# Two edge layers as steps between the last tiles of a dense layer, and a third in the same block

## What was changed

The stages conv_edges, painn_edges and mlp_edges are gone, and the classes ConvEdges, PainnEdges and MlpEdges do their work inside the block of node_layers. Of the dense layer's 79 x 8 slots (a slot is three matmuls of one tile), the conv steps take every sixth from slot 340 on, and the painn steps, in three parts of two slots each, those from slot 480 to 637. On every engine the steps stand in program order between the dense tiles' own instructions. The dense layer now uses two accumulator buffers, since the third and the two buffers of the attention sums go to the steps. The rounded half hi of conv and mlp sums is made by ACT in place of DVE, masks of equal keys are kept from the earlier layers for conv and from painn for mlp, roots are Ln and Exp with one ACT table set loaded at the start, tables of indices stay in SBUF, and mlp's weights replace fc's once the last dense tile is done. Semaphores of both attention layers are shared, without a change of order. The core of the diff:

```diff
+    X1_MACROS = ENDS // 2
+    CONV_W, PAINN_W = 12 * KC, 20 * KC
+    PACE = 6
+    CONV = (ENDS + 2) * KC + 4
+    PAINN = CONV + PACE * (ET + 3) + 2
+    SIDE_END = PAINN + PACE * (ET + 6) + 1
+    def conv_step(g):
+        n, r = divmod(g - CONV, PACE)
+        return n - 2 if r == 0 and 0 <= n < ET + 4 else None
+    def painn_part(g):
+        n, r = divmod(g - PAINN, PACE)
+        return (n - 3, r // 2) if r % 2 == 0 and 0 <= n <= ET + 6 else (None, None)
...
+class ConvEdges:
...
+    def sum_edges(self, pe, t):
+        h = self.hold
+        pe.wait_ge(self.weighed, t + 1)
+        pe.wait_ge(self.x_in[t % 4], 32 * (t // 4 + 1))
+        if t:
+            pe.wait_ge(self.carried, t)
+            pe.wait_ge(self.sums_out, t)
+        pe.matmul(h.sum_ps, h.weighted[t % 2][:, :], h.x_src[t % self.ROWS], start=True, stop=True).then_inc(self.summed, 1)
...
+    def turn(self, pe, t):
+        h = self.hold
+        pe.wait_ge(self.sums_out, t + 1)
+        if t:
+            pe.wait_ge(self.lo_done, t)
+        for k in range(self.KC):
+            last = pe.transpose(h.t_ps[:, k * P:(k + 1) * P], h.sums[:, k * P:(k + 1) * P], h.ident[:, :])
+        last.then_inc(self.turned, 1)
...
+    def product(self, pe, t):
+        h = self.hold
+        pe.wait_ge(self.lo_done, t + 1)
+        if t == 0:
+            pe.wait_ge(self.w_lo_done, self.KC)
+        if t >= 2:
+            pe.wait_ge(self.z_done, t - 1)
+        out = h.y_ps[t % 2]
+        for k in range(self.KC):
+            pe.matmul(out, h.t_hi[:, k, :], h.w_hi[:, k, :], start=(k == 0), stop=False)
+            pe.matmul(out, h.t_hi[:, k, :], h.w_lo[:, k, :], start=False, stop=False)
+            last = pe.matmul(out, h.t_lo[:, k, :], h.w_hi[:, k, :], start=False, stop=(k == self.KC - 1))
+        last.then_inc(self.multiplied, 1)
...
+    def round_sums(self, act, t):
+        h = self.hold
+        act.wait_ge(self.turned, t + 1)
+        if t:
+            act.wait_ge(self.multiplied, t)
+        act.activation(h.t_hi[:, :, :].rearrange("p k c -> p (k c)"), h.t_ps, ACT.Copy).then_inc(self.hi_done, 1)
...
+    def split_sums(self, dve, t):
+        h = self.hold
+        dve.wait_ge(self.hi_done, t + 1)
+        dve.tensor_tensor(h.t_lo[:, :, :].rearrange("p k c -> p (k c)"), h.t_ps,
+                          h.t_hi[:, :, :].rearrange("p k c -> p (k c)").bitcast(F32), ALU.subtract).then_inc(self.lo_done, 1)
...
+class PainnEdges:
...
+    def turn_sums(self, pe, t):
+        h, f = self.hold, self.F
+        pe.wait_ge(self.sums_out, t + 1)
+        pe.wait_ge(self.xt_out, min(t + 2, ET))
+        pe.transpose(h.turn_ps[:, 0:P], h.psums[:, 0:4 * f], h.ident[:, :])
+        for c in range(3):
+            last = pe.transpose(h.turn_ps[0:2 * f, (1 + c) * P:(2 + c) * P], h.psums[:, (4 + 2 * c) * f:(6 + 2 * c) * f],
+                                h.ident[:, :])
+        last.then_inc(self.sums_turned, 1)
...
+    def out_one(self, pe, t):
+        h, f = self.hold, self.F
+        if t == 0:
+            pe.wait_ge(self.w_scaled, 2)
+        pe.wait_ge(self.st_out, 2 * t + 2)
+        if t:
+            pe.wait_ge(self.o1_out, t)
+        pe.matmul(h.o1_ps[:, 0:P], h.o1s[:, :], h.sums_t[:, 0, :], start=True, stop=True)
+        pe.matmul(h.o1_ps[:, P:4 * P], h.o1v[:, :], h.sums_t[0:2 * f, 1:4, :], start=True, stop=True).then_inc(self.o1_done, 1)
...
+    def copy_sums_t(self, act, t):
+        h, f = self.hold, self.F
+        act.wait_ge(self.sums_turned, t + 1)
+        if t:
+            act.wait_ge(self.o1_done, t)
+        act.activation(h.sums_t[:, 0, :], h.turn_ps[:, 0:P], ACT.Copy).then_inc(self.st_out, 1)
+        act.activation(h.sums_t[0:2 * f, 1:4, :].rearrange("p c e -> p (c e)"), h.turn_ps[0:2 * f, P:4 * P],
+                       ACT.Copy).then_inc(self.st_out, 1)
...
+class MlpEdges:
...
+    def round_pair(self, act, t):
+        h = self.hold
+        if t >= 2:
+            act.wait_ge(self.multiplied, t - 1)
+        for n in range(2):
+            ks = slice(n * self.KC // 2, (n + 1) * self.KC // 2)
+            act.wait_ge(self.turned, 2 * t + n + 1)
+            act.activation(h.t_hi[t % 2][:, ks, :].rearrange("p k c -> p (k c)"), h.t_ps[n], ACT.Copy).then_inc(self.hi_done, 1)
...
+        c.w_raw, c.mask, c.tabs, c.ident, c.index = fc_raw, e.mask, tabs, ident, e.index
+        c.sum_ps, c.t_ps = e.sum_ps[:, 0:512], e.sum_ps[:, 512:1024]
+        c.y_ps = [e.misc_ps[:, :], h_ps[2][:, :]]
...
+        p.turn_ps, p.o1_ps, p.o2_ps = e.sum_ps[:, 0:512], e.misc_ps[:, :], h_ps[2][:, :]
+        p.feat_ps, p.psum_ps = e.sum_ps[:, 512:512 + 4 * F], e.sum_ps[:, 512 + 4 * F:512 + 14 * F]
...
+                def beside(g):
+                    if g == CONV - 4:
+                        for s in range(2):
+                            pool.wait_ge(x1_stored[s], x1_landed(GM + X1_MACROS - 2 + (s + GM + X1_MACROS) % 2))
+                        for t in range(3):
+                            conv.gather(pool, t)
+                    n = conv_step(g)
+                    if n is not None:
+                        if n == 2:
+                            for m in (GM + X1_MACROS - 2, GM + X1_MACROS - 1):
+                                pool.wait_ge(y_stored[m % 2], res_landed(m))
+                        if 0 <= n - 2 < ET:
+                            conv.scatter(pool, n - 2)
+                        if n + 5 < ET:
+                            conv.gather(pool, n + 5)
+                    n, part = painn_part(g)
+                    if part == 0:
+                        if n == -3:
+                            for s in range(2):
+                                pool.wait_ge(conv.x2_stored[s], 8 * ET)
+                            painn.gather(pool, -4)
+                        if n < ET:
+                            painn.gather(pool, n)
...
                 for s in range(2):
+                    pool.wait_ge(painn.stored[s], 16 * ET)
+                    pool.wait_ge(conv.y_scattered[s], 8 * ET)
                     pool.wait_ge(y_stored[s], res_landed(MACROS - 2 + s))
+                for t in range(2):
+                    mlp.gather(pool, t)
+                for n in range(-2, ET + 1):
+                    if n + 4 < ET:
+                        mlp.gather(pool, n + 4)
+                    if n >= 1:
+                        mlp.scatter(pool, n - 1)
+                for s in range(2):
...
-                    if 3 <= h < GH + 3:
+                    if 3 <= h < GH:
                         pe.wait_ge(evac_done, h - 2)
-                    elif h >= GH + 3:
-                        pe.wait_ge(summed, h - 2 - GH)
...
+                def normed_products(u):
+                    h = GH + u
+                    m, j, _ = halves_of[h]
+                    if h == first_half[m]:
+                        pe.wait_ge(lo_done, FILLS * (m + 1))
+                    if u < 2:
+                        pe.wait_ge(evac_done, GH - 1 + u)
+                    else:
+                        pe.wait_ge(summed, u - 1)
+                    out = h_ps[u % 2][:, :]
+                    for k in range(KC):
+                        if u == 0:
+                            pe.wait_ge(fc_lo_done, k + 1)
+                        xh = x_hi[m % 2][:, k, j * P:(j + 1) * P]
+                        xl = x_lo[m % 2][:, k, j * P:(j + 1) * P]
+                        pe.matmul(out, xh, fc_hi[:, k, :], start=(k == 0), stop=False)
+                        pe.matmul(out, xh, fc_lo[:, k, :], start=False, stop=False)
+                        last = pe.matmul(out, xl, fc_hi[:, k, :], start=False, stop=(k == KC - 1))
+                        if k == KC - 1:
+                            last.then_inc(tile_done, 1)
+                        for after, f in fills(h):
+                            if k == after:
+                                fill(m + 1, f)
+                        beside(KC * u + k)
+                def beside(g):
+                    n = conv_step(g)
+                    if n is not None:
+                        if 0 <= n < ET:
+                            conv.product(pe, n)
+                        if 0 <= n + 1 < ET:
+                            conv.turn(pe, n + 1)
+                        if 0 <= n + 2 < ET:
+                            conv.sum_edges(pe, n + 2)
+                    n, part = painn_part(g)
+                    if part == 0:
+                        if 0 <= n < ET:
+                            painn.turn_sums(pe, n)
+                        if 0 <= n - 2 < ET:
+                            painn.out_two(pe, n - 2)
+                        if 0 <= n < ET:
+                            painn.out_one(pe, n)
+                        if 0 <= n + 2 < ET:
+                            painn.turn_x(pe, n + 2)
+                    if part == 1 and 0 <= n + 1 < ET:
+                        painn.sum_edges(pe, n + 1)
+                    if part == 2 and 0 <= n + 2 < ET:
+                        painn.features(pe, n + 2)
...
+                for u in range(TILES):
```

(279 more changed lines are left out.)

1690 lines of the change are left out of this document (643 added, 1047 removed).

## The computation

```python
x = _layernorm(x + _L0_gnn_ref(...))   # two attention layers, then h @ Wfc + bfc on all nodes
x = _layernorm(x + _L1_gnn_ref(...))   # relu(segment_sum((h @ weight)[src] * edge_weight, dst))
x = _layernorm(x + _L2_gnn_ref(...))   # scalars and vectors: features, messages, segment_sum, two products
x = _layernorm(x + _L3_gnn_ref(...))   # relu([x[src], x[dst]] @ W.T + b), segment_sum over src
```

## Where the time went without the edit

| | before |
|---|---|
| time, median of 3 runs | 2831.24 us (2824.75 to 2838.4) |
| the profiled execution: time, span | 2823.99 us, 2822.0 us |
| granted TensorE clock, mean of the span | 0.909 |
| busy share: PE, DVE, ACT, POOL | 85%, 57%, 38%, 36% |
| moved over DMA | 397.10 MB, mean 141 GB/s |

### One profiled run, no edit

One profiled execution on the slowest core, in us unless ns is written; L12 is line 12 of the kernel. 1 busy time (PEld: TensorE's weight loads), 2 busy tenths in 40 slices (PEclk: granted clock), 3 DMA queues, 4 the chain that ended last, 5 costly groups with the idle time before them and its releaser, 6 DMA issues. The chain is left out here.

```text
span 2822.0 us, 34902 instructions
## 1 busy us (share of the span) xinstructions
PE 2406.8 (85%) x10787; PEld 1901.1 (67%) x10787; DVE 1619.8 (57%) x4787; ACT 1072.4 (38%) x1998; POOL 1029.8 (36%) x999
## 2 busy tenths in 40 slices
PE   6958682996899989889899999999999948586597
PEld 5747571775688867668678887887888835364465
DVE  7736460673466833334336663888888849255465
ACT  5921110221156622112125553565544425254143
POOL 1063237006222244540522220556555544451232
PEclk9978795898999999889999999999999979686799
DMA  5323250533257722222226764566544356443432
GB/s 185 135 71 109 84 174 24 165 138 114 85 178 253 247 87 64 80 67 88 67 80 216 254 222 142 189 192 202 201 165 161 128 163 208 146 129 118 133 95 69
DMA packets 176570, 397.10 MB, mean 141 GB/s; under 512 B 52087, under 2 KB 78494, under 8 KB 175486
## 3 DMA queue, kind: packets, MB, share of 16 engines
q0 software_dynamic: 65424, 184.83, 21.7%
q1 hardware_dynamic: 111002, 210.52, 20.8%
HBM read 224.84 MB, written 170.42 MB: 140 GB/s over the span
## 5 line engine op out<-in xcount | busy, mean ns | idle before, releaser
L1518 PE MATMUL g_h_ps<-held_w_hi,g_x_hi 128*128 128x512 f32 x1264 | 521.7, 413 | 22.7 <-issue 19.7
L1520 PE MATMUL g_h_ps<-held_w_hi,g_x_lo 128*128 128x512 f32 x1264 | 504.1, 399 | 23.7 <-issue 23.2
L1519 PE MATMUL g_h_ps<-held_w_lo,g_x_hi 128*128 128x512 f32 x1264 | 502.8, 398 | 17.5 <-issue 16.4
L1554 ACT ACTIVATE g_act_t<-g_t_ps,g_b_col 128x256 f32<-128x256 f32 (+1 forms) x640 | 261.3, 468 | 587.8 <-PE g_t_ps L1492 428.6
L591 DVE CUSTOM_DVE_ANT_0 g_prod<-g_h_sb,g_a_rows 128x256 f32<-128x256 f32 x632 | 224.6, 421 | 255.2 <-ACT g_h_sb L489 188.3
L1640 DVE CAST g_x_hi<-g_act_t 128x512 fp32r<-128x512 f32 (+1 forms) x320 | 164.5, 514 | 292.3 <-ACT g_act_t L1554 242.0
L420 PE MATMUL g_h_ps<-g_w_hi,g_x_hi 128*128 128x512 f32 x616 | 251.0, 407 | 90.8 <-issue 43.2
L1520 PEld LDWEIGHTS g_h_ps<-held_w_hi,g_x_lo 128*128 128x128 f32 x1264 | 242.2, 192 | 82.6 <-issue 30.2
L1518 PEld LDWEIGHTS g_h_ps<-held_w_hi,g_x_hi 128*128 128x128 f32 x1264 | 242.7, 192 | 73.7 <-issue 27.8
L1519 PEld LDWEIGHTS g_h_ps<-held_w_lo,g_x_hi 128*128 128x128 f32 x1264 | 243.3, 192 | 70.0 <-issue 26.7
L421 PE MATMUL g_h_ps<-g_w_lo,g_x_hi 128*128 128x512 f32 x616 | 249.2, 405 | 27.7 <-issue 27.6
(11 more groups left out here) (395 smaller groups left out, 4357.6 us busy)
## 6 DMA issues: line engine op xcount, KB each, us to landing
h<-g_h_sb SPq DMA_DIRECT2D x158, 512.0 KB
g_x_in<-h SPq DMA_DIRECT2D x59, 512.0 KB
g_x_in<-in_dram SPq DMA_DIRECT2D x40, 512.0 KB
h<-g_rows_own SPq DMA_DIRECT2D x40, 512.0 KB
x<-fc_x SPq DMA_DIRECT2D x20, 512.0 KB
x<-conv_x SPq DMA_DIRECT2D x20, 512.0 KB
x<-painn_normed SPq DMA_DIRECT2D x20, 512.0 KB
g_w_raw<-in_dram SPq DMA_DIRECT2D x12, 512.0 KB, 4.5
```

The lines of the kernel that those rows point to most:

```text
L1518: pe.matmul(out, xh, wh, start=(k == 0), stop=False)
L1519: pe.matmul(out, xh, wl, start=False, stop=False)
L1520: last = pe.matmul(out, xl, wh, start=False, stop=(k == KC - 1))
L1554: last = act.activation(act_t[:, k, 0:width], t_ps[f % 2][:, c, 0:width], ACT.Relu, bias=b_col[:, m // GM, k:k + 1])
```

## Measured

New time over old: 0.9529, so faster.

The changed kernel takes 2689.38 us (median of 10 runs, 2682.86 to 2705.0) against 2825.54 us (10 runs too): a ratio of 0.9529, 95% interval 0.9499 to 0.956, so about 133 us less. Its profiled execution has a span of 2697.3 us, 124.7 us under the one of before.

What follows compares the result with a forecast made beforehand. The prediction took TensorE to bound the dense layer. From 370 us removed it subtracted 192 for moved work, 25 for delays, 20 for hand-overs and 25 for the last layer's start: 108 us saved, 2723 us, range 2660 to 2790.

Steps and rivals of the forecast that it cites:

- The sum: Whole kernel: 370 - 192 - 25 - 20 - 25 = 108 us saved, giving 2723 us.
- 370 us: Stretch from 2265 to 2635 us, behind the dense layer: claimed to be removed from the path.
- 192 us of moved TensorE work: Dense layer: roughly 947 moved TensorE instructions, at 0.203 us each, add about 192 us.
- 20 us of hand-overs: Inside the moved stages: two hand-overs, rows stored and then gathered, put at 10 us each.
- 25 us of delays: Dense stretch with the moved work: VectorE, near 0.85 busy and in order, delays TensorE by 25 us.
- 25 us for the last layer's start: Before the last layer: about 25 of 45 us stay, since its weights replace the dense layer's in place.
- VectorE's share: Dense stretch with the moved work: VectorE busy near 0.85 of some 433 us.
- TensorE-bound: Dense layer: TensorE bounds it, busy for all 400 us from 1840 to 2240 us, one instruction per 0.203 us.
- The prediction's strongest way to the other side: Interleaved stretch: program order makes TensorE wait 295 us over 40 steps, clock falls; about 2865 us, chance of slower 0.09.
- The step that failed: Last layer: its own steps, 178 us long before, stay bound by TensorE, 154 us busy.

## Looking back

### Why the prediction was right, and where it was not

The kernel takes about 133 us less (ratio 0.9529) mainly because two edge layers that left TensorE idle now run while it works on dense tiles. This is shown: with the same steps in the same block, but behind the last dense tile, it took 2786.3 us in place of 2689.4, and the ratio to before was 0.9862. So the placing between tiles is worth about 94 us; the single block, with no barriers, and the shorter last layer give about 39 us. (The 94 us compare with these steps as they are; a single block with more buffers, in which the steps wait less for each other, was not run.)

**The sum held.** The prediction took 370 us out, put 192 us of moved TensorE work, 20 us of hand-overs and 25 us of delays back into the dense stretch, and kept 25 us for the last layer's start: 108 us saved. In the profiled executions 372.5 us went, 241.7 came back in the dense stretch, and the start takes 19.9 us: 110.9 saved. The terms can be compared as well. The moved work was priced at the dense stretch's own rate, one instruction per 0.203 us; TensorE's busy time in the stretch grew from 249.0 to 444.1 us, so by about 195 for the 192. For hand-overs and delays together 45 us were put, and TensorE was idle for 43.3 of the 487.4 us: 14.9 in the conv steps, 15.3 in the painn steps, 8.1 between the two and 5.0 ahead of them. So delays took some 30 us and hand-overs 13, where 25 and 20 were put. Neither was worked out from a row, and that their sum came out is in part luck.

Two reasons were not right. VectorE's share was put near 0.85, with delays because of it; the share was 0.70 (339.2 of 487.4 us), and delays came all the same, as the 5.0 us ahead of the first conv sum, which ended when VectorE came to that step's mask in its program order. And the 25 us for the last layer's start were put down to its weights, which replace the dense layer's; the longest wait in it, 16.2 us, ended with the layer's first gather, and the first weights were split only just behind that, from 2523.0 to 2524.3 us.

**Where the gain lay.** Most of it is hand-overs, not shorter steps. A dense tile takes 6.44 us, so the six slots beside a step (0.75 of a tile) take 4.83. Nineteen steps of each layer go from the first to the last edge sum (conv) and turned sum (painn); these are their first and last starts, before, in one block behind the dense layer, and between the tiles:

```profile
L1945 PEld LDWEIGHTS conv_sum_ps<-conv_x_src,conv_mask x40: 186/189/337, 2295.7 to 2401.2; 128*128 128x128 f32 x40
L2326 PE MATMUL painn_sums_t_ps<-painn_ident,painn_sums x20: 324/376/477, 2444.9 to 2578.7; 128*128 128x128 f32 x20
```
```profile
L1172 PEld LDWEIGHTS g_sum_ps<-conv_x_src,conv_weighted x40: 190/192/337, 2264.4 to 2390.7; 128*128 128x128 f32 x40
L1439 PEld LDWEIGHTS g_sum_ps<-g_ident,painn_sums x20: 179/224/370, 2427.4 to 2579.8; 128*128 128x128 f32 x20
```
```profile
L1172 PEld LDWEIGHTS g_sum_ps<-conv_x_src,conv_weighted x40: 190/192/338, 2033.6 to 2223.5; 128*128 128x128 f32 x40
L1439 PE MATMUL g_sum_ps<-g_ident,painn_sums x20: 270/273/421, 2283.0 to 2485.2; 128*128 128x128 f32 x20
```

With the dense work beside the steps taken off:

| us | before | in one block, behind the dense layer | between the tiles |
|---|---|---|---|
| 19 conv steps | 105.5 | 126.3 | 189.9 - 91.8 = 98.1 |
| 19 painn steps | 133.8 | 152.4 | 202.2 - 91.8 = 110.4 |
| the rest: starts, hand-overs, ends | 133.2 | 78.0 | 53.1 |
| all | 372.5 | 356.7 | 261.6 |

Of the 110.9 us, 80.1 come from the rest and 30.8 from the steps. Before, three first gathers behind barriers held TensorE for 88.1 us. One block alone cut the rest by 55.2 us and gave 39.4 of it back: a conv step took 6.65 us in place of 5.55, a painn step 8.02 in place of 7.04. TensorE waited inside them, 37.6 us for conv's rounded halves lo (9.0 before) and 20.5 for ScalarE's copies of painn's sums (10.3 before). The new conv steps keep sums and turned rows in single buffers, where the old ones had two; that this is the reason is read from the program and was not tested. Between the tiles these two waits are 9.3 and 2.6 us, since dense matmuls lie in them (a third, for ScalarE's copies of painn's turned sums, grew from 8.9 to 12.4).

**TensorE-bound was said too strongly.** The prediction added the moved work to a stretch that TensorE already fills. The dense tiles alone fill TensorE (249.0 of 249.0 us busy); with steps between them it is not full. Doubling the conv products, 2.72 us of matmuls a step, lengthened a step by 1.56 us only (9.99 to 11.56) and the kernel by some 22 us; 2.03 us more of VectorE work a step lengthened it by 1.05 us, and the kernel by some 22. TensorE, VectorE and ScalarE each have one program order for both chains, and the waits that are left go between them (with the extra VectorE work, TensorE waited 22.6 us for conv's halves lo from 2040 to 2235 us, in place of 9.3). The Trainium skill says of two of the queues, in "TensorE: Matmul & The Clock Gate", under "Architectural detail", that ScalarE and VectorE are strict first-in first-out; these runs fit that, but don't test it. The prediction's strongest way to the other side, 2865 us with each step as long as before and the clock falling (its sum was not shown), did not happen: the waits are there, but a dense tile's work lies in most of them.

**The step that failed: the last layer.** The prediction said that its steps stay bound by TensorE. They were not bound by it before, though it was busy for 132.7 of the 140 us from 2660 to 2800: the 7.95 us a step fell to 7.26 with the same matmuls, 10.6 us over the layer. VectorE's groups and what it waited for in the last layer before, 2660 to 2800 us:

```profile
L2853 DVE TENSOR_TENSOR mlp_t_lo<-mlp_t_ps,mlp_t_hi 128x512 fp32r<-128x512 f32 x34 | 23.5, 692 | 1.2
L2851 DVE CAST mlp_t_hi<-mlp_t_ps 128x512 fp32r<-128x512 f32 x34 | 23.3, 686 | 2.4 <-issue 1.7
L2869 DVE TENSOR_TENSOR mlp_pre<-mlp_m_ps,mlp_b_rows 128x512 f32<-128x512 f32 x18 | 12.3, 685 | 4.2 <-PE mlp_m_ps L2740 4.2
...
L2878 DVE TENSOR_TENSOR mlp_z<-mlp_sums,mlp_own 128x512 f32<-128x512 f32 x17 | 11.8, 693 | 31.6 <-ACT mlp_sums L2797 31.6
```

VectorE was busy for 94.3 of these 140 us and stood for 36.2 more behind ScalarE (31.6 for the copied sums, 4.6 for the root), and for TensorE only 4.2, in one wait: its chain with ScalarE paced the step, and TensorE's high busy share hid that. After, TensorE is full; it is busy for all of the 80 us from 2560 to 2640, of which this is the first half:

```profile
2560.00:2600.00 40.00, 40.00 (x187) 31.02 (x186) 20.53 (x38) 18.98 (x38) 17.51 (x18) 1.00 0.39 118
```

It was hardly the rounding that moved from VectorE to ScalarE: with that put back the step was 7.35 us (one execution), and TensorE was still full, 120.0 us of 120. What is left are the sums that VectorE now reads from the accumulator without ScalarE's copy, ScalarE's copy of the own rows that is gone (0.62 us a step), the kept masks, the new root and the seven table loads of 1.28 us that are gone from the 140 us; these were not run apart, so which of them it was stays open.

**What stays open.** The profiled spans differ by 124.7 us, the medians by 136.2. The part ahead of the dense layer's first addition took 1763.4 us in the one profile of before and 1736.4 to 1760.2 in five of kernels with the change. Whether it became shorter or only varies is not settled.

### What to carry to other kernels

When short stages stand behind a stretch in which one engine is full, look first at what their starts and hand-overs cost (here 133 of 372 us), and set the work between the full stretch's instructions, each link of its chain one step later than the one before. Price it at that stretch's own rate per instruction plus, here, a tenth of the whole stretch for waits (487.4 us against 249 and 192). Merging stages into one block without such work to cover them gave little here (15.8 us of the 372.5), since the chain's steps then wait longer for each other.

### What the runs showed of the hardware

After some waits, TensorE's clock costs a second time. The timeline of the changed kernel at two conv steps, 11 us apart, behind a wait of 2.68 us and one of 1.84 us (start, duration):

```profile
2095.32 0.50 PE L1194 MATMUL g_h_ps<-conv_w_hi,conv_t_hi 128*128 128x512 f32 x1 [2.68 <-DVE conv_t_lo L1286]
2095.65 0.39 PE L1195 MATMUL g_h_ps<-conv_w_lo,conv_t_hi 128*128 128x512 f32 x1
2095.88 0.39 PE L1196 MATMUL g_h_ps<-conv_w_hi,conv_t_lo 128*128 128x512 f32 x1
...
2106.54 0.66 PE L2402 MATMUL g_t_ps<-g_ident,g_x_in 128*128 128x128 f32 x4 [1.84 <-issue]
2106.95 0.63 PE L1194 MATMUL g_misc_ps<-conv_w_hi,conv_t_hi 128*128 128x512 f32 x1
2107.38 0.63 PE L1195 MATMUL g_misc_ps<-conv_w_lo,conv_t_hi 128*128 128x512 f32 x1
...
2110.68 0.40 PE L1194 MATMUL g_misc_ps<-conv_w_hi,conv_t_hi 128*128 128x512 f32 x1
2110.91 0.40 PE L1195 MATMUL g_misc_ps<-conv_w_lo,conv_t_hi 128*128 128x512 f32 x1
```

Behind the second wait, matmuls of 512 columns follow each other every 0.43 us, at a granted clock of 0.53 (2106.95 to 2110.36), and every 0.23 us from 2110.68 on, at 1.00. Eight of them at 0.43 in place of 0.23 us cost some 1.6 us, an estimate from these rows, nearly as much as the wait. Behind the first wait, though the longer one, they follow each other every 0.23 us at clock 1.00. So a wait does not always bring the lower level, and what decides is not shown here. The Trainium skill's "TensorE: Matmul & The Clock Gate", under "Wait — 56ns, not 53.3ns?", gives 426.7 ns at the lower clock, which agrees, and 215.7 ns at the higher, where this trace has 0.23 us.
